# Expert down product: one wait for three chunks of low halves, or one wait per chunk

## The edit

The wait for all three GpSimd low halves at the head of the down product is taken out. In the first row tile each of the chunks 4 and 5 waits for its own low half, and the last chunk for the third; the second row tile waits for none of them. The matmuls and their order are the same, and no other engine's program is touched.

```diff
             def down(b, p):
                 pe.wait_ge(dw_split, b * DV + DV)
-                pe.wait_ge(dw_split_pool, b * (FCH - DV) + (FCH - DV))
                 pe.wait_ge(h_split, b * FCH + FCH)
                 if not isinstance(b, int) or b >= 2:
                     pe.wait_ge(y_ready, b - 1)
                 for t in range(2):
                     for c in range(FCH - 1):
+                        if t == 0 and c >= DV:
+                            pe.wait_ge(dw_split_pool, b * (FCH - DV) + (c - DV + 1))
                         passes(bank[5 + p][:, t * D:(t + 1) * D], [ht[:, p, i, c, t * P:(t + 1) * P] for i in range(2)],
                                [dw_s[:, p, i, c * D:(c + 1) * D] for i in range(2)], c == 0, False)
+                    if t == 0:
+                        pe.wait_ge(dw_split_pool, b * (FCH - DV) + (FCH - DV))
                     for i in range(2):
```

## The computation

```python
def step(acc, p):
    uw, ub, gw, gb, dw, db, w = p
    h = jax.nn.silu((xf @ gw.T + gb) * (xf @ uw.T + ub))
    return (acc + w[:, None] * (h @ dw.T + db), None)
```

## The kernel as it stood

| what | value |
|---|---|
| median of three runs | 1173.26 us |
| the profiled execution's own time | 1170.31 us |
| its span | 1168.5 us |
| TensorE busy | 1055.8 us (90%) |
| VectorE, ScalarE, GpSimd busy | 820.5, 836.0, 737.3 us |
| low halves of the down weights on GpSimd (L625) | 117 times, 938 ns each, from 576.5 us to 1145.9 us |
| idle time of TensorE ahead of the down product's first-pass matmuls (L1255) | 16.2 us, 14.4 us of it ended by L625 |

### Profiler output for the unedited kernel

The page is one execution under the profiler, slowest core; times in us unless marked ns, Lnnn a source line. Parts: engine busy times, 40 slices in busy tenths (PEclk is TensorE's granted clock), DMA queues, the critical chain, the costliest instruction groups (busy, mean ns, idle before and its releaser), DMA issues.

```text
span 1168.5 us, 29369 instructions
## 1 busy us (share of the span) xinstructions
PE 1055.8 (90%) x8776; PEld 966.2 (83%) x8776; DVE 820.5 (70%) x1930; ACT 836.0 (72%) x1988; POOL 737.3 (63%) x1037
## 2 busy tenths in 40 slices
PE   2877989898989898989899999999999999999994
PEld 2555878787878787878899999999999999999994
DVE  5376556566666656654888888888888888888871
ACT  5565858676767675854777778777887777777882
POOL 5344737263636354532477877878787888887885
PEclk9888999999999999989999999999999999999998
DMA  9790102020201011401532222225621254125510
GB/s 331 244 301 28 42 33 69 26 67 27 67 27 62 32 36 36 156 34 62 199 90 33 36 36 36 36 47 168 211 61 28 31 152 94 30 36 151 158 47 2
DMA packets 62772, 98.36 MB, mean 84 GB/s; under 512 B 9424, under 2 KB 52432, under 8 KB 61072
## 3 DMA queue, kind: packets, MB, share of 16 engines
q1 hardware_dynamic: 47648, 78.16, 21.0%
q0 software_dynamic: 15088, 19.75, 8.9%
HBM read 130.13 MB, written 37.50 MB: 143 GB/s over the span
## 4 chain that ended last, share of the span: by engine, by line
PE 33%; DVE 21%; ACT 20%; issue 19%; POOL 3%; DVEq 1%; DMA 1%; POOLq 0%; ACTq 0%; SPq 0%
PE bank L1255 7%; DVE gu_s L1182 7%; PE bank L1257 6%; PE bank L1256 6%; DVE gu_s L1175 5%; ACT hf L838 4%; PE bank L1348 3%; PE bank L1386 3%; PE bank L1379 3%; DVE ys L1211 2%; ACT sm L742 2%; PE bank L1358 2%; DVE hf L1195 2%; DVE sm L1031 2%; ACT ht L842 2%
## 5 line engine op out<-in xcount | busy, mean ns | idle before, releaser
L1255 PE MATMUL bank<-xt_h,gu_s 128*128 128x256 f32 (+1 forms) x1014 | 289.6, 286 | 6.0 <-DVE hf L1195 3.5
L634 POOL TENSOR_TENSOR ht<-hf,ht 128x256 fp32r<-128x256 f32 (+1 forms) x273 | 228.8, 840 | 91.7 <-ACT ht L842 80.7
L1256 PE MATMUL bank<-xt_l,gu_s 128*128 128x256 f32 (+1 forms) x1014 | 286.6, 283 | 0.0
L1257 PE MATMUL bank<-xt_h,gu_s 128*128 128x256 f32 (+1 forms) x1014 | 286.0, 282 | 0.0
L1182 DVE TENSOR_TENSOR gu_s<-raw_gu,gu_s 128x512 fp32r<-128x512 f32 (+1 forms) x273 | 193.6, 731 | 64.0 <-ACT gu_s L849 63.9
L1255 PEld LDWEIGHTS bank<-xt_h,gu_s 128*128 128x128 f32 (+1 forms) x1014 | 191.6, 189 | 6.8 <-DVE xt_l L1203 2.9
L1257 PEld LDWEIGHTS bank<-xt_h,gu_s 128*128 128x128 f32 (+1 forms) x1014 | 191.4, 189 | 0.0
L1256 PEld LDWEIGHTS bank<-xt_l,gu_s 128*128 128x128 f32 (+1 forms) x1014 | 190.8, 188 | 0.0
L831 ACT ACTIVATE gs<-bank,bias 128x256 f32<-128x256 f32 x234 | 110.4, 472 | 87.9 <-PE bank L1257 76.1
L646 POOL DMA_INDIRECT out_dram<-ys,dest x78 | 125.6, 1610 | 54.4 <-POOL ht L634 30.7
L742 ACT ACTIVATE sm<-sm,least 128x256 f32<-128x256 f32 x256 | 127.3, 501 | 35.1 <-DVE least L1031 34.5
(11 more groups left out here) (182 smaller groups left out, 2679.4 us busy)
## 6 DMA issues: line engine op xcount, KB each, us to landing
raw_gu<-in_gu_dram SPq DMA_DIRECT2D x39, 1648.0 KB
raw_dw<-in_dw_dram SPq DMA_DIRECT2D x39, 768.0 KB
xs_dram<-zrec SPq DMA_DIRECT2D x6, 1677.0 KB, 19.0
xr<-xs_dram SPq DMA_DIRECT2D x39, 258.0 KB
xwin<-xt_dram SPq DMA_DIRECT2D x8, 640.0 KB
raw_dw<-in_dw_dram SPq DMA_DIRECT2D x78, 64.0 KB
xg<-in_x_dram SPq DMA_DIRECT2D x8, 512.0 KB, 7.1
xt_dram<-xt SPq DMA_DIRECT2D x8, 512.0 KB, 3.7
```

The costliest lines, as they stand in the source:

```text
L634: nc.gpsimd.tensor_tensor(low, hf[0:m, ring(c), :], ht[0:m, p, 0, c, :].bitcast(F32), ALU.subtract).then_inc(h_split, 1)
L1255: nc.tensor.matmul(dst, lhs[0], rhs[0], start=start, stop=False)
L1256: nc.tensor.matmul(dst, lhs[0], rhs[1], start=False, stop=False)
L1257: return nc.tensor.matmul(dst, lhs[1], rhs[0], start=False, stop=stop)
```

## Expected

The prediction took TensorE to bound the expert loop. Of about 22 us lost at the wait for GpSimd's low halves it expected to gain about 17 us, since other engines must follow: 1156 us, range 1151 to 1167.

## Timing with the edit

Run time went up by 0.64%.

The changed kernel takes 1180.88 us (median of seven runs, 1175.67 to 1182.61), the kernel before 1172.3 us in the same set: a ratio of 1.0064, 95% interval 1.0044 to 1.0084. It became slower by 8.6 us. The profiled execution of the changed kernel took 1182.61 us with a span of 1180.8 us, 12.3 us more than the span before.

A forecast was written before the change was run, and what follows sets the result against it.

The forecast's parts named there:

- TensorE is the engine that sets the pace: Expert loop, 620 to 1130 us: TensorE's only sizeable idle is 13.6 us waiting for GpSimd, so time given back moves the end.
- The allowance for the other engines: Expert loop: GpSimd has some 1.2 us of waiting per block to give, VectorE and ScalarE must follow; 17 of 22 us stays.
- The price of the wait: Head of the down product: 14.4 us of idle plus 0.23 us more for each of 36 waits, about 22 us lost.
- The split waits cost nothing: Inside the down product: waits per chunk stand on semaphores already high and should cost next to nothing.
- The rival named for the slower side: Block tied through GpSimd and ScalarE; TensorE waits elsewhere, pauses inside the product add about 6 us: 1179 us; chance slower 0.03.

## Looking back

### Why the prediction was wrong

**Main cause.** The changed kernel is slower, 1180.88 us against 1172.3, because TensorE, freed of its wait, lets ScalarE and then GpSimd start earlier in each block, and GpSimd then gets ahead of a VectorE instruction that it slows. The two are GpSimd's first low half of the hidden values in a block (L634) and the second of VectorE's subtractions that make the low halves of the next block's gate and up weights (L1182). GpSimd started 0.12 to 1.27 us behind that subtraction in all of 32 blocks before; now it starts 0.11 to 0.17 us ahead of it in 28 of 32. The subtraction then takes 1.09 us on average instead of 0.68, VectorE sets the pace of the loop, and the block grows from 15.16 to 15.47 us. Over the traced loop that is 9.2 us, near the 8.6 us between the medians.

The proof has two sides. With the split waits kept, and GpSimd only held until that subtraction was done, the kernel took 1151.16 us against 1180.88 for the change, and the subtraction was back at 0.68 us. With the whole wait put back at the head and the split waits left in, it was 0.68 us too, and the kernel took 1171.77 us. Not all of the 29.7 us that the hold gave is the loss undone: it also freed VectorE's third rounding copy (L1175), which was long before and after the change alike (0.93 us, then 0.42), and so that kernel fell below the kernel before as well.

**The step that failed** was the first one, "TensorE is the engine that sets the pace". It was read from TensorE's having only that one wait as idle time, 13.6 of 510 us, and from ScalarE waiting 66.9 us for it. Two loops were nearly equally long in the kernel before. One ran from GpSimd's third low half of the down weights through TensorE's wait, the down product, the next two gate chunks and ScalarE back to GpSimd. The other was VectorE's own program, with the three short detours through ScalarE in which it waits 1.68, 0.53 and 0.27 us per block. VectorE showed only 83% busy in the loop, but its busy time and those three waits made 506.7 of 510 us, and both numbers stood in the profile before. The waits did not shrink when TensorE ran ahead: they are as long in the changed kernel.

In the traced blocks VectorE waited only 0.10 us longer ahead of its first two products than it does with the change. Without that its block would still have been 15.06 us. So an estimate from these numbers of the most that the split could bring, had no instruction changed its length, is 0.10 us in 39 blocks, some 4 us, not 17. That TensorE does not set the pace of the changed kernel was tried: given four more matmuls per block it took 1175.47 us, less than the 1180.88 us without them. For the kernel before, the tie of the two loops is read from its trace.

The Trainium skill (Perfetto Trace Analysis, Identifying the Most-Contended Engine) says that the engine with the highest occupancy is the most contended one and to optimise it first, and to judge TensorE's headroom by the share of its peak arithmetic that it reaches (MFU) and the busy share of its weight loads. Here both the matmuls (496.4 of 510 us) and the weight loads (489.4) pointed to TensorE, and the measurements above decide.

**The allowance for the other engines** ("VectorE and ScalarE must follow a shorter block too") took 5 us off as if durations were fixed. They are not here: nothing in VectorE's or GpSimd's program was touched, and VectorE's subtractions for the low halves of the gate and up weights went from 731 to 784 ns on average, 14.5 us over the kernel.

**The price of the wait**, 22 us for the stalls at the head of the down product, their refilling included, has the right size. With GpSimd held in both kernels, so that neither of the two VectorE instructions is slowed, the split is worth 24.5 us (1175.62 against 1151.16 us). That is no exact test of it, as TensorE's wait was longer there, 18.6 us against 13.6 us in the same stretch. In the kernel as it stood this gain could not show, since VectorE, with one of those two instructions slowed before and both after, was as slow as TensorE with its wait.

**The split waits cost nothing**, as forecast: with the whole wait put back at the head and the split waits left in, the kernel took 1171.77 us, a ratio of 0.9999 (0.9982 to 1.0016) to the kernel before.

**The rival named for the slower side** had TensorE waiting as long at other places, which it does (12.5 us for VectorE in place of 13.6 us for GpSimd), and its time of 1179 us is near the measured one. That nearness is a coincidence: it put the extra time on pauses inside the product, where the trace has 2.1 us of idle time ahead of the first passes in the whole kernel, and the tie on GpSimd and ScalarE; the extra lies in VectorE's slowed subtraction.

### What to carry to other kernels

Before pricing a wait of the busiest engine, add up busy time and the waits that the change will not shorten for every other engine over the same stretch: an engine at 83% whose idle time is all short round trips to a neighbour can be the pace, and then removing the wait only moves it. When a change shifts the phase of two engines that slow each other, compare the durations of identical instructions place by place, not the group's mean; a spread like 0.68 and 1.17 us of the same form was such a collision here. It can be ordered away: one wait that makes GpSimd start behind VectorE's instruction rather than just ahead of it was worth 29.7 us here with the split, and cost 3.6 us without it.

### What the runs showed of the hardware

In these traces VectorE and GpSimd lengthen each other's instructions, and the one that starts second is the longer one. A VectorE subtraction of two operands in on-chip memory (L1182, 128x512) takes 0.68 us undisturbed and took 1.17 us when it started 0.12 us behind a GpSimd subtraction of 0.73 us; the GpSimd one took 0.94 us instead of 0.73 when it started 0.34 us behind the VectorE one. VectorE's rounding copy (128x512) went from 0.42 to 0.97 us in the same way. The product with one operand in a bank (L1195) stayed at 0.46 to 0.49 us in all those blocks. The Trainium skill (SBUF — State Buffer, Who interferes with whom) says that a VectorE instruction with two SBUF inputs contends with a GpSimd instruction that reads SBUF, that the loser blocks fully, and that issue order decides. The rows agree on the order, and nearly on the full block: in the block after the change GpSimd's instruction ended at 825.51 us and VectorE's at 826.07 us, so that 0.56 of the 0.68 us which the latter takes undisturbed lay behind the former's end.

The loop falls into patterns that repeat block after block: 15.48 to 15.58 us in 28 of 32 blocks with the change, and 14.55 to 14.62 us in 21 of 33 with the same work and one more wait on GpSimd.
